# Attention: the product of probabilities and values in four column strips instead of two

**Trace summary.** One profiled execution on the slowest core, in us unless ns is written; L12 is line 12 of the kernel. 1 busy time (PEld: TensorE's weight loads), 2 busy tenths in 40 slices (PEclk: granted clock), 3 DMA queues, 4 the chain that ended last, 5 costly groups with the idle time before them and its releaser, 6 DMA issues. The chain is left out here.

```text
span 2418.3 us, 47017 instructions
## 1 busy us (share of the span) xinstructions
PE 2346.1 (97%) x15904; PEld 2135.3 (88%) x15904; DVE 1511.0 (62%) x3759; ACT 1130.1 (47%) x2678; POOL 1067.9 (44%) x1201
## 2 busy tenths in 40 slices
PE   7999999999999969999999999889999999999997
PEld 6899999999999968889989998679999999999996
DVE  7777777777777754555555555645555555555555
ACT  5665666666666644555555555522222222222222
POOL 4866666666666640222222222323333343333434
PEclk9999999999999989999999999989999999999999
DMA  4111111111111121222222222221111111111110
GB/s 158 48 46 53 47 51 50 48 51 46 53 44 53 40 81 39 67 67 67 67 67 67 67 64 69 87 105 40 53 39 43 55 46 52 39 39 55 46 43 27
DMA packets 107018, 137.68 MB, mean 57 GB/s; under 512 B 12432, under 2 KB 103696, under 8 KB 106896
## 3 DMA queue, kind: packets, MB, share of 16 engines
q1 hardware_dynamic: 106896, 136.04, 17.9%
HBM read 98.25 MB, written 37.75 MB: 56 GB/s over the span
## 5 line engine op out<-in xcount | busy, mean ns | idle before, releaser
L1580 ACT ACTIVATE c_hid<-c_p_f,c_b_col 128x512 f32<-128x512 f32 x192 | 132.4, 690 | 510.0 <-PE c_p_f L1719 504.1
L1626 DVE CAST c_hid_hi<-c_hid 128x512 fp32r<-128x512 f32 x192 | 103.8, 540 | 316.9 <-ACT c_hid L1580 316.9
L1736 PE MATMUL c_p_f<-c_w_hi,c_hid_hi 128*128 128x384 f32 x768 | 258.7, 337 | 4.1 <-DVE c_hid_lo L1628 4.1
L391 POOL TENSOR_TENSOR a_hlr_lo<-a_hlr,a_hlr_hi 128x384 fp32r<-128x384 f32 x256 | 257.8, 1028 | 10.9 <-ACT a_hlr_hi L520 10.9
L1737 PE MATMUL c_p_f<-c_w_lo,c_hid_hi 128*128 128x384 f32 x768 | 258.5, 337 | 0.0
L1738 PE MATMUL c_p_f<-c_w_hi,c_hid_lo 128*128 128x384 f32 x768 | 258.1, 336 | 0.0
L1717 PE MATMUL c_p_f<-c_xT_hi,k_w_hi 128*128 128x512 f32 x576 | 231.7, 402 | 1.2 <-DVE c_xT_lo L1612 1.2
L1528 POOL TENSOR_TENSOR c_r_rms<-c_mean_sq,k_exponent 128x1 f32<-128x1 f32 x64 | 49.2, 769 | 405.5 <-DVE c_mean_sq L1645 405.5
L1719 PE MATMUL c_p_f<-c_xT_hi,k_w_lo 128*128 128x512 f32 x576 | 227.8, 395 | 0.0
L1718 PE MATMUL c_p_f<-c_xT_lo,k_w_hi 128*128 128x512 f32 x576 | 226.4, 393 | 0.0
L398 POOL TENSOR_TENSOR a_rstd<-a_var,k_exponent 128x1 f32<-128x1 f32 x128 | 70.4, 550 | 258.7 <-ACT a_normed L527 257.6
(11 more groups left out here) (201 smaller groups left out, 6876.5 us busy)
## 6 DMA issues: line engine op xcount, KB each, us to landing
x_scratch<-k_x_out SPq DMA_DIRECT2D x128, 192.0 KB, 2.2
c_x_in<-x_scratch SPq DMA_DIRECT2D x32, 768.0 KB, 4.5
k_x_ring<-x_scratch SPq DMA_DIRECT2D x68, 192.0 KB, 2.5
a_xT_in<-in_x_T_dram SPq DMA_DIRECT2D x64, 192.0 KB, 2.4
k_x_ring<-in_x_dram SPq DMA_DIRECT2D x64, 192.0 KB, 2.9
b_x_res<-x_scratch SPq DMA_DIRECT2D x64, 192.0 KB, 2.8
out_dram<-c_o_out SPq DMA_DIRECT2D x64, 192.0 KB, 1.9
a_adj_in<-in_adj_dram SPq DMA_DIRECT2D x64, 64.0 KB, 1.8
```

The costliest lines, as they stand in the source:

```text
L391: pool.tensor_tensor(hlr_lo[:, m, :], hlr[:, m, :], hlr_hi[:, m, :].bitcast(F32), ALU.subtract).then_inc(done, 1)
L1736: pe.matmul(p_f2[b][:, 0:D], hid_hi[par][:, c], w2_hi[:, f, :], start=(f == 0), stop=False)
```

**Old kernel.**

| what | value |
|---|---|
| median of 3 runs | 2419.35 us (2417.95 to 2420.59) |
| the profiled execution | 2420.09 us, span 2418.3 us |
| TensorE, matmuls (PE) | 2346.1 us, 97% of the span |
| TensorE, weight loads (PEld) | 2135.3 us, 88% |
| VectorE (DVE) | 1511.0 us, 62% |
| ScalarE (ACT) | 1130.1 us, 47% |
| mean granted TensorE clock | 0.989 |

**Computes.**

```python
scores = jnp.einsum('bhqd,bhkd->bhqk', q, k) * scaling
scores = scores + attn_bias[:, None, :, :]
attn = jax.nn.softmax(scores, axis=-1)
ctx = jnp.einsum('bhij,bhjd->bhid', attn, v)
```

**Patch.** Each head's product is made in four instructions: 32 query rows each as stationary tile, written to a quarter of the partitions of the bank. The moving operand, 49 columns of values, is the same in all four. There are 2,048 products in place of 1,024.

```diff
-                                for half in range(2):
-                                    r = slice(half * (S // 2), (half + 1) * (S // 2))
+                                for part in range(4):
+                                    r = slice(part * (S // 4), (part + 1) * (S // 4))
                                     mm = pe.matmul(p_c[r, h * VC:(h + 1) * VC], pT_sb[:, t, w, r], v_sb[j.slot][:, h, :],
                                                    start=True, stop=True)
```

**Predicted.** The prediction took TensorE, busy for all 100 us, to bound the attention stage. Sixteen product rounds of 55 instead of 67 ns save 0.19 us a block, 12 us over 64 blocks: 2408 us, range 2396 to 2446 us.

**After the run.** Change in run time: -0.27%.

The changed kernel takes 2412.49 us (median of 7 runs, 2411.03 to 2415.86) against 2419.35 us for the kernel before on the same chip: a ratio of 0.9973, 95% interval 0.9961 to 0.9984. That is 6.9 us less. The profiled execution of after has a span of 2412.1 us.

The account below looks back on a forecast made before the run.

Parts of the forecast that it names:

- the rounds: Attention's products of probabilities and values: four records begin together, again 16 rounds, now 43 + 12 = 55 ns instead of 67.
- The danger named: Column strips don't run as row strips: a record every 28 ns, 1.79 us per block, 2465 us; slower by over 0.2%: 0.30.
- what a round is made of: Product round of 67 ns: 43 ns streaming 49 columns of values, other 24 ns put down to loading 64 stationary columns.
- side remark: If a product round is all load, it falls to 43 ns of streaming: 0.69 us per block, kernel 2395 us.
- the main sum: Products per block: 16 rounds of 55 ns, 0.88 us instead of 1.07 us, 0.19 us less, 12 us over 64 blocks.
- whatever the products gain moves the end by the same amount, 64 times: Attention stage: TensorE is the limit, busy all 100 us, so each block's product saving of 0.19 us reaches the end.

**Why the prediction was right, and where it was not.**

The forecast of 2408 us, faster, came true in direction; the kernel took 2412.5 us, 6.9 us less than before where some 11 to 12 were forecast. The main cause of the gain: with two strips of 64 stationary columns the load of the weights let a round of products (the records, one for each strip, that begin together) start only every 58 ns, and with four strips of 32 columns one starts every 44 ns, held now by the streaming of the 49 moving columns, so that a block's products need 0.84 us instead of 1.07 us. About half of that is lost again, since the transposes of the probabilities must wait for VectorE to read the scores.

**Right: the rounds.** The forecast said that four records would begin together, 16 rounds would remain, and a round would become 12 ns shorter because half as many columns are loaded. The trace after shows four beginning together and rounds that are 14 ns shorter. The danger named, a record only every 28 ns, did not come: the 64 records of a block take 0.84 us, 13 ns each, and with 25 moving columns 0.68 us, 10.7 ns each.

**Wrong: what a round is made of.** The forecast divided a block's 1.07 us by 16 rounds and took the 67 ns as 43 ns of streaming and then 24 ns of load, of which half would go. But 0.14 us of the 1.07 us is the start and end of the group of products, and inside it load and streaming run side by side; the longer of the two sets the round. With two strips of 64 columns a round takes 58 ns whether 49 or only 25 columns move, and 84 ns with 98. So the load takes 58 ns for 64 columns (32 ns for 32, 112 ns for 128), and the streaming 44 ns for 49 columns (84 ns for 98). The change took the round from the load of 64 columns to the streaming of 49. The prediction's side remark, that a round which is all load falls to the 43 ns of streaming, was the better mechanism, and its 43 ns was measured as 44; its 0.69 us for the group left out the 0.14 us of start and end. That the main sum came close for a block (0.19 us forecast, 0.23 us measured) is partly luck: 12 ns was half of a load that it took to stand behind the streaming, and the measured 14 ns is the difference between a load and a streaming.

The Trainium skill ("TensorE: Matmul & The Clock Gate", section "LDWEIGHTS (loading the stationary operand)") has the load's time go with the stationary columns alone, columns / 1.2 ns, an estimate of 27, 53 and 107 ns for 32, 64 and 128 columns. The runs agree on what a column costs: 32, 58 and 112 ns, each about 5 ns above that estimate.

**Wrong: "whatever the products gain moves the end by the same amount, 64 times".** It was argued from TensorE being busy for all of 100 us. The 64 groups lost 14.6 us and the end 6.9 us. In the kernel before, TensorE loaded the probabilities 0.14 us after VectorE had read the scores, and the transposes began 2.88 us after the scores' start; a saving of 0.23 us used up that lead. Since then the transposes begin 2.69 us after the scores in nearly every step, however short the products are: with 25 moving columns the group was 0.68 us and they began at 2.69 us all the same. Their group also grew from 0.79 to 0.85 us, as its first load is no longer made ahead. That leaves 0.149 us a step in 53 steps, and nothing in the last eight, which stood at the wait already. With three projection matmuls placed ahead of the transposes, two strips took 2419.15 us, the same as before, and four strips 2407.92 us: there the change is worth 11.2 us and, in the same 53 steps, 0.220 us a step. So it is the wait that took the difference, and not something that four strips do to later work.

The Trainium skill's page "TensorEngine Tiling (Array Packing)" warns in "PSUM Bottleneck" that tiling speeds up TensorE but not the emptying of PSUM. This trace agrees: VectorE's two reads take 1.29 us before and after, and became what the next transposes wait for (the banks that they read hold the scores, not the products that were split).

**Open.** In the profiled executions the end of the attention took 0.9 us more after the change, with a granted clock of 0.59 instead of 1.00 between 1555 and 1560 us. Whether the change had a part in that is not shown: over the kernels with two and with four strips this end varies between 25.1 and 27.3 us in no order. Why a load takes about 5 ns besides its columns, and why four strips with 25 moving columns fall out of step (34 ns a round over the group, 32 ns as long as four begin together), was not found.

**What to carry to other kernels.**

A fully busy TensorE is no proof that every nanosecond saved on it arrives: look for the wait that is nearly reached, by laying the releasing engine's end beside the start that hangs on it, and compare that lead (here 0.14 us) with the saving (0.23 us). When products are narrow, vary the moving and the stationary columns one at a time before splitting further: if half the moving columns change nothing, the load holds the round and narrower strips help, until streaming takes over. To know a round's time, read it between two starts inside the group: dividing the group by its rounds spread 0.14 us of start and end over them and made 58 ns look like 67. A saving that runs into a wait can be had by putting independent work of the same engine in front of it.

**What the runs showed of the hardware that was not expected.**

Column strips load and stream side by side: with 64 stationary columns, halving the moving columns left a round at 58 ns. Four strips kept the pace of two: 44 ns a round with 49 moving columns, 84 ns with 98. Four strips ran 64 loads and 64 matmuls in as little as 0.68 us, one pair in 10.7 ns, where the scores before had a record every 28 ns. Moving three projection matmuls between two groups of transposes cost nothing measurable (ratio 0.9998), where 6 to 12 us had been estimated from a first projection that starts 0.31 us rather than 0.23 us before its successor.
